# An attention kernel's loop written out, and its causal mask moved from TensorE to VectorE's maximum

### What does this kernel compute?

```python
q = jnp.einsum('bxy,iyk->bxik', x, Wq).reshape(h, b, t, hs)
k = jnp.einsum('bxy,iyk->bxik', x, Wk).reshape(h, b, t, hs)
wei = jnp.einsum('hbqd,hbkd->hbqk', q, k) * hs ** (-0.5)
causal = jnp.tril(jnp.ones((t, t), dtype=bool))
wei = jnp.where(causal, wei, -jnp.inf)
wei = jax.nn.softmax(wei, axis=-1)
out = jnp.einsum('hbqk,hbkd->hbqd', wei, v)
```

### Which lines change?

The loop over 14 iterations becomes a Python loop, so that its 28 pairs are written out, and the waits compare with constants instead of registers. The mask's matmul is gone. VectorE's negated `tensor_reduce` becomes one `tensor_tensor_reduce`, which adds a mask row held in SBUF (BF16, seven tiles of zeros and one triangle), writes the sum back to PSUM and takes the maximum. The sign is turned in ScalarE's copy of the maxima row. `q_mx` is held once per group instead of twice for both groups, so its copy is made per group, after the scores of the pair before have read it; `CONSTS` follows the number of constants.

```diff
-    "x": [55], "dup": [68, 82], "v_store": [95, 157], "v_load": [159], "m1": [69], "m0": [158],
+    "x": [55], "dup_q": [88, 164], "dup_k": [82], "v_store": [95, 157], "v_load": [159], "m1": [69], "m0": [158],
...
-        q_mx = sb("q_mx", [D + 1, 2, 2 * HD], F32R)
+        q_mx = sb("q_mx", [D + 1, 2, HD], F32R)
...
-        ident_b = sb("ident_b", [P, P], BF16)
-        mask_b = sb("mask_b", [P, P], BF16)
+        mask_b = sb("mask_b", [P, NT * P], BF16)
...
+            def dup_q(p, g):
+
+                at0 = in_register(sp, p.at(2 * QK, QK))
+                at1 = in_register(sp, p.at(20, UNITS * (g + 1) - 20))
+                sp.wait_ge(qkhi_ok, at0)
+                if positive(at1):
+                    sp.wait_ge(st_ok, at1)
+                sp.dma_start(q_mx[0:D, g, :].bitcast(F32),
+                             q_st[0:D, p.par, HD * g:HD * g + HD].bitcast(F32)).then_inc(dupq_in[g], 16)
+
+            def dup_k(p):
+
+                sp.wait_ge(qkhi_ok, p.at(2 * QK, 2 * QK))
+                sp.dma_start(k_st[D:P, p.par, :].bitcast(F32), k_st[0:D, p.par, :].bitcast(F32)).then_inc(dupk_in, 16)
...
-                a.copy(m_rows[:, :], mx[0:NT, 0:P]).then_inc(mrow_ok, 1)
+                a.activation(m_rows[:, :], mx[0:NT, 0:P], ACT.Copy, scale=-1.0).then_inc(mrow_ok, 1)
...
-                v.tensor_reduce(m_col[:, g, t:t + 1], src, AX.X, ALU.max, negate=True).then_inc(mxr_ok, 1)
+                v.tensor_tensor_reduce(src, src, mask_b[:, (NT - 1 - t) * P:], 1.0, -3e38, ALU.add, ALU.max,
+                                       accum_out=m_col[:, g, t:t + 1]).then_inc(mxr_ok, 1)
...
-                    mm(mx[:, c0 + a:c0 + b], q, k_st[:, p.par, HD * g + a:HD * g + b], start=True, stop=True)
-                    if b < n:
-                        yield
-                mm(mx[:, c0 + n - P:c0 + n], ident_b[:, :], mask_b[:, :], start=False, stop=True,
-                   skip_group_check=True).then_inc(mx_ok, 1)
-                yield
+                    last = mm(mx[:, c0 + a:c0 + b], q, k_st[:, p.par, HD * g + a:HD * g + b], start=True, stop=True)
+                    if b == n:
+                        last.then_inc(mx_ok, 1)
+                    yield
...
-                    last = mm(sT[:, k % 2, o:o + n], k_one[:, p.par, ks], q_mx[:, p.par, qs], start=False, stop=True)
+                    last = mm(sT[:, k % 2, o:o + n], k_one[:, p.par, ks], q_mx[:, g, q0:q0 + n], start=False, stop=True)
...
-    for half in loop(eng, 1, PAIRS // 2 - 1):
+    for half in range(1, PAIRS // 2 - 1):
```

More of the change, by code:

```diff
@@ L131, in at2 @@
         return self.half * per + (self.c // 2) * per + more
-CONSTS = 7
+CONSTS = 5
 def positive(value):
@@ L276, in adaln_block @@
         v_in = sem("v_in")
-        dup_in = sem("dup_in")
+        dupq_in = [sem("dupq_in0"), sem("dupq_in1")]
+        dupk_in = sem("dupk_in")
         mx_ok = sem("mx_ok")
@@ L470, in m_copy @@
                 sp.wait_ge(mrow_ok, p.at(2, g + 1))
-                sp.dma_start(q_mx[D:D + 1, p.par, HD * g:HD * g + HD].bitcast(F32), m_rows[:, :].bitcast(F32)).then_inc(m_in, 16)
+                sp.dma_start(q_mx[D:D + 1, g, :].bitcast(F32), m_rows[:, :].bitcast(F32)).then_inc(m_in, 16)
             def o_store(p, g, ch):
@@ L520, in step @@
                     if att:
+                        for g in due(SP_AT, "dup_q", s + TICKS):
+                            dup_q(p, g)
                         for i in due(SP_AT, "o_store", s):
@@ L532, in step @@
                     if nxt:
-                        for i in due(SP_AT, "dup", s):
-                            dup(p + 1, i)
+                        for g in due(SP_AT, "dup_q", s):
+                            dup_q(p + 1, g)
+                        for i in due(SP_AT, "dup_k", s):
+                            dup_k(p + 1)
                         for i in due(SP_AT, "v_store", s):
@@ L560, in _ @@
             g.memset(ident[:, :], 0.0).then_inc(const_ok, 1)
-            g.memset(ident_b[:, :], 0.0).then_inc(const_ok, 1)
             g.memset(mask_b[:, :], 0.0).then_inc(const_ok, 1)
             g.memset(mhalf[:, :], -0.5).then_inc(const_ok, 1)
[L564 to L569, removed]
+            pool.wait_ge(const_ok, 3)
+            g.affine_select(out=ident[:, :], in_=ident[:, :], compare_op=ALU.not_equal, fill=1.0, base=0,
                             pattern=[[-1, P]], channel_multiplier=1).then_inc(const_ok, 1)
-            pool.wait_ge(const_ok, 7)
+            tri = mask_b[:, (NT - 1) * P:]
+            g.affine_select(out=tri, in_=tri, compare_op=ALU.is_ge, fill=NEG, base=0,
+                            pattern=[[-1, P]], channel_multiplier=1).then_inc(const_ok, 1)
+            pool.wait_ge(const_ok, CONSTS)
             def layer_norm1(p):
@@ L642, in evac_qk @@
                     act.wait_ge(st_ok, p.at(20, -20))
-                if positive(p.at(32, -32)):
-                    act.wait_ge(dup_in, p.at(32, -32))
+                if positive(p.at(16, -16)):
+                    act.wait_ge(dupq_in[0], p.at(16, -16))
+                    act.wait_ge(dupq_in[1], p.at(16, -16))
+                    act.wait_ge(dupk_in, p.at(16, -16))
                 dst = q_st if u < QK // 2 else k_st
@@ L1011, in _ @@
             last.then_inc(prep_pe, 1)
-            pe.wait_ge(const_ok, 7)
+            pe.wait_ge(const_ok, CONSTS)
             def trans_weights(n):
@@ L1081, in max_scores @@
                 if t == 0:
-                    pe.wait_ge(dup_in, p.at(32, 32))
+                    pe.wait_ge(dupk_in, p.at(16, 16))
                     pe.wait_ge(qklo_ok, p.at(2 * QK, 2 * QK))
@@ L1112, in scores @@
                     pe.wait_ge(m_in, p.at(32, 16 * g + 16))
+                    pe.wait_ge(dupq_in[g], p.at(16, 16))
                 if positive(p.at(20, k - 1)):
@@ L1301, in _ @@
             run(step, pe)
-def loop(eng, a, b):
-    with eng.Fori(a, b) as half:
-        yield half
 def run(step, eng):
```

### What does the profiler show before the change?

One profiled execution on the slowest core, in us unless ns is written; L12 is line 12 of the kernel. 1 busy time (PEld: TensorE's weight loads), 2 busy tenths in 40 slices (PEclk: granted clock), 3 DMA queues, 4 the chain that ended last, 5 costly groups with the idle time before them and its releaser, 6 DMA issues.

```text
span 1864.6 us, 38460 instructions
## 1 busy us (share of the span) xinstructions
PE 1747.2 (94%) x11902; PEld 1538.4 (83%) x11902; DVE 1357.7 (73%) x2871; ACT 727.3 (39%) x1430; POOL 225.1 (12%) x523
## 2 busy tenths in 40 slices
PE   2489999999999999999999999999999999999984
PEld 1367888888888888888888888888888888888883
DVE  4667777777777777777777777777777777777764
ACT  1234344444434444444344344433444444344330
POOL 0011111111111111110111111111111110111000
PEclk7679999999999999999999999999999999999996
DMA  7223332323333232333322233323232333322210
GB/s 148 60 59 88 91 86 66 78 77 94 82 82 90 61 79 78 88 82 82 90 78 72 76 80 92 83 80 91 62 79 79 88 82 82 91 75 75 65 50 31
DMA packets 193690, 147.92 MB, mean 79 GB/s; under 512 B 153848, under 2 KB 168184, under 8 KB 189496
## 3 DMA queue, kind: packets, MB, share of 16 engines
q1 hardware_dynamic: 193592, 146.97, 30.6%
HBM read 75.17 MB, written 37.95 MB: 61 GB/s over the span
## 4 chain that ended last, share of the span: by engine, by line
PE 83%; DVE 8%; issue 5%; DMA 2%; SPq 1%; ACT 0%; DVEq 0%; POOL 0%; POOLq 0%; ACTq 0%
PE po L1141 21%; PE mx L1097 8%; PE sT L1119 8%; PE sT L1121 8%; PE pF L1045 6%; PE pS L1045 5%; PE pF L1049 5%; PE pF L1047 5%; PE pS L1047 5%; PE pS L1049 5%; PE pS L1074 3%; DVE m_col L856 2%; PE mx L1100 2%; PE pF L1161 1%; SPq L412 1%
## 5 line engine op out<-in xcount | busy, mean ns | idle before, releaser
L1141 PEld LDWEIGHTS po<-area 128*128 128x128 f32 x4608 | 688.1, 192 | 37.0 <-DMA area<-v_scr 1.2
L1141 PE MATMUL po<-area 128*128 128x65 f32 x4608 | 677.3, 262 | 1.3 <-DMA area<-v_scr 0.9
L856 DVE TENSOR_REDUCE m_col<-mx 128x1 f32<-128x128 f32 (+7 forms) x512 | 384.0, 756 | 196.2 <-PE mx L1100 174.9
L677 ACT ACTIVATE area<-sT 128x512 f32<-128x512 f32 (+1 forms) x640 | 346.0, 556 | 413.7 <-PE sT L1121 411.1
L1119 PE MATMUL sT<-q_st,k_st 128*128 128x512 f32 (+3 forms) x768 | 297.6, 394 | 1.8 <-DMA q_mx<-m_rows 1.7
L1097 PE MATMUL mx<-k_st,q_st 128*128 128x512 f32 (+3 forms) x768 | 267.9, 381 | 19.4 <-DVE m_col L856 19.0
L1121 PE MATMUL sT<-q_mx,k_one 65*128 65x512 f32 (+3 forms) x768 | 282.5, 376 | 0.0
L592 POOL TENSOR_SCALAR_AFFINE_SELECT area<-area 128x128 f32<-128x128 f32 (+1 forms) x384 | 141.8, 374 | 965.8 <-ACT area L677 965.8
L662 ACT COPY tok<-pS 128x512 f32<-128x512 f32 x192 | 112.3, 585 | 221.8 <-PE pS L1049 221.8
L1045 PE MATMUL pS<-w_hi,h_hi 128*128 128x512 f32 x384 | 170.8, 445 | 9.5 <-DVE q_st L846 5.2
L1097 PEld LDWEIGHTS mx<-k_st,q_st 128*128 128x128 f32 x768 | 144.5, 192 | 33.3 <-DVE m_col L856 22.3
(11 more groups left out here) (139 smaller groups left out, 2666.0 us busy)
## 6 DMA issues: line engine op xcount, KB each, us to landing
q_mx<-q_st SPq DMA_DIRECT2D x32, 512.0 KB, 4.4
k_st<-k_st SPq DMA_DIRECT2D x32, 512.0 KB, 4.2
v_scr<-tok SPq DMA_DIRECT2D x64, 256.0 KB, 2.1
area<-v_scr SPq DMA_DIRECT2D x64, 256.0 KB, 3.4
o_scr<-o_pos SPq DMA_DIRECT2D x128, 128.0 KB, 2.0
area<-o_scr SPq DMA_DIRECT2D x32, 512.0 KB, 3.4
rows<-mod_scr SPq DMA_DIRECT2D x32, 512.0 KB, 3.9
rows<-mod_scr SPq DMA_DIRECT2D x32, 256.0 KB, 4.2
```

The costliest lines, as they stand in the source:

```text
L677: a.activation(probs[:, k % SLOTS, 0:UCOLS[u]], sT[:, k % 2, 0:UCOLS[u]], ACT.Exp, scale=SCALE).then_inc(exp_ok, 1)
L856: v.tensor_reduce(m_col[:, g, t:t + 1], src, AX.X, ALU.max, negate=True).then_inc(mxr_ok, 1)
L1141: last = mm(po[:, t % 4, :], probs[:, k % SLOTS, o + P * i:o + P * (i + 1)], v_pos[:, p.par, g, kt, :], start=(u in (0, 3) and i == 0), st ...
```

### How fast was the old version?

| what | before |
|---|---|
| median of three runs | 1866.02 us |
| profiled execution, its time and its span | 1866.49 us, 1864.6 us |
| TensorE matmul busy | 1747.2 us (94%) |
| TensorE weight loads busy | 1538.4 us (83%) |
| VectorE busy | 1357.7 us (73%) |
| ScalarE busy | 727.3 us (39%) |
| granted TensorE clock, mean | 0.969 of full speed |
| share of the chain that ended last | TensorE 83%, VectorE 8%, "issue" 5% |
| matmuls of the maxima waiting for VectorE's maxima | 19.0 us, 21 times |

### What was expected?

TensorE, busy 94% of the span, was taken to bound the kernel. 1866 us less 30 (mask's matmuls) and 17 (loop ends), plus 12 (longer maximum), gave 1831 us, range 1803 to 1885.

### Did it help?

Run time went down by 2.4%.

The changed kernel takes 1819.61 us (median of four runs, 1818.02 to 1824.19) against 1866.11 us before: a ratio of 0.976, 95% interval 0.9737 to 0.9784, so 46.5 us faster. It lies within the range, 11 us under the point that was predicted.

The account below looks back on a forecast made before the run.

Parts of the forecast that it names:

- The mask's matmuls: On TensorE, 512 matmuls adding the causal mask go: 20 us by next starts, 37 us by chain share, 30 us taken.
- The loop: At the loop's branch, a loop end costs about 1.2 us; times 14 iterations, writing it out saves 17 us.
- waits on constants: In the written-out loop, waits on constants in place of registers may give a little more; no size given.
- The fused maximum: On VectorE, likely one pass, 100 ns more each, 51 us over 512, mostly hidden by slack; TensorE waits about 12 us more.
- The other side: VectorE's fused maximum takes two passes per column, about 500 ns more each, 256 us; about 1910 us; slower had 0.19.
- The copies of the queries per group: Query copies, now one per group and tied to the scores before, have tens of microseconds to spare.

### Why was the prediction right, and where its sum was off?

The direction, the main mechanism and the order of the terms were right. The forecast of 1831 us took 30 us for the mask's matmuls, 17 us for the loop ends and gave 12 us back for VectorE's longer maximum; measured were 1819.6 us. The main cause is the 512 mask matmuls that left TensorE, which bounds the kernel (busy 94% of the span before and after): dropping them alone took the kernel from 1865.8 to 1835.1 us.

- **The mask's matmuls, forecast 30 us.** The sum had two prices, 20 us by the 40 ns by which one of them moved the next matmul, and 37 us by its 2% of the chain that ended last, and took a value between them; it rightly did not go by its row of 231 ns, which overlaps its neighbours and would have given 118 us. Alone, with the loop kept, it was 30.7 us; that the value between the two fell so close is luck. In a program that is written out it is 41.3 us (1849.8 to 1808.6 us), 1.36 us per pair (53.13 to 51.77).
- **The loop, forecast 17 us.** It was read off as the difference of two distances in the chain, 54.47 us across a loop end and 53.27 us inside. Written out alone, the kernel gained 16.0 us. What costs there is VectorE's way back to the loop's head: from its branch to its next instruction pass 2.8 to 3.1 us, and in the end looked at it starts its first maximum 0.80 us after the scores are there. Counting 14 loop ends was one too many; the trace has 13 long distances.
- **The step that failed: the two gains were added as if they were independent.** That waits on constants might give a little more was said, and left out of the sum. With the mask gone, writing out the loop is worth 26.5 us, not 16.0, and both together bring 57.4 us (1865.96 to 1808.58) where the parts make 46.7. These 10.7 us are nearly all of the 11 us by which the sum was off. About 6 of them are seen in the loop: the mean distance from pair to pair, over 26 pairs, is 53.87 us before, 53.19 with the loop written out, 52.70 without the mask and 51.78 with both, so both together give 0.24 us more per pair than the parts. In a pair that touches no loop end and without the mask, the program in the loop takes 52.10 us and the one written out 51.77; with the mask that difference is about half as large (53.3 to 53.13). Whether the waits on registers do it, or the instructions that compute their values (6,200 recorded instructions fewer), wasn't taken apart. The other 4 to 5 us lie outside these pairs or in the scatter of the runs; the stretch ahead of the loop alone differed by up to 4 us among the profiles of these four kernels.
- **The fused maximum, forecast 12 us.** With the plain maximum in its place the kernel took 1810.2 us, so it costs 9.4 us. The 12 us came from no row, and the step to it was only roughly right. The instruction runs at the rate of the plain one (767 against 756 ns), and what is added is a second instruction, a 138 ns read of the accumulator. It adds only 26 us to VectorE's busy time, half of the 51 us that were allowed, but a larger part of that reaches the end than was thought. That an engine was 73% busy didn't hide the cost: TensorE waits for its results in a fixed order in every pair and starts 0.05 us after the read has ended; 0.24 of the 0.35 us that a pair gets longer lie at the matmuls and transposes of the maxima.
- **The other side, two passes per column and 1910 us,** didn't come: 1024 columns took 1233 ns fused and 1224 ns plain. Its price of 500 ns was low: the plain maximum takes 288 ns for 128 columns and 1224 ns for 1024, so a second pass over 576 columns would be about 600 ns, an estimate from these rows.
- **The copies of the queries per group** were forecast to cost nothing, and cost nothing that the runs can tell: 1808.6 us with the old copies and 1810.2 us with the new.

### What carries over to other kernels?

On an engine that bounds a kernel, don't price an instruction by its own row, and take how far it moves the next one's start as a lower bound only: 231 ns in the row and 40 ns to the next start were 60 to 80 ns of time here. Measure the distance of one recurring instruction through the whole trace; it tells a cost per iteration from a cost per loop end, and so what writing out a loop can bring. And don't add gains as if they were apart: what a faster engine runs into next (here, what the loop adds inside each pair) can weigh more once the first cost has gone.

### What was not expected of the hardware?

A loop with half as many ends was slower, 1893.4 against 1865.8 us. With a body of four pairs TensorE stood idle 3.00 us at a loop end and then ran 5.4 us at half its clock, and the instructions fetched rose from 0.95 to 2.74 MB; with a body of two pairs TensorE went through the same place with no such stop, and VectorE alone was late. A loop end cost about 1.2 us with two pairs and 4.7 to 6.9 us with four (58.0 and 60.2 less 53.3). The Trainium skill gives about 108 ns for a compare-and-branch (Advanced Engine Details and Errata, section Control Flow Timing). With two pairs, ScalarE's next instruction comes 0.12 us after its branch, which agrees; VectorE's comes 2.8 to 3.1 us after it, so for the price of a loop end the measurement decides.

The first pairs differ in part for a reason that isn't in the program. The changed kernel reached the maxima row of the second pair's second group at 185.59 us, the kernel before at 180.55. The kernel with four pairs per iteration, whose code up to there is that of the kernel before, needed 184.13 us. The granted clock between 100 and 200 us was 0.88 in both late ones and 0.94 before, so some 4 us of such a difference come without any change to the code up to there, together with the lower clock of the profiled execution.
